# A 400-word clear between GpSimd's indirect sends, and two token rows for each result in the last round

## The chip, the cores and the metric

One core of one Trainium2 chip runs the kernel. Its engines have instruction queues of their own and meet at semaphores: TensorE (PE in the profile, PEld its weight loads), VectorE (DVE), ScalarE (ACT), GpSimd (POOL) and SyncE (SP), which here only starts transfers. The metric is the device time of one execution in microseconds, the median of several runs.

## The reference, cut to what matters

An attention block and a mixture-of-experts block over 8 batches of 512 tokens with 128 numbers each:

```python
x = x + layernorm(attention(layernorm(x)))        # one head of 128, causal
x = x + layernorm(ffn(layernorm(x)))
# ffn(x): a second attention (16 heads of 4, causal) with a residual, then
t = rmsnorm(x).reshape(-1, 128)                   # 4096 tokens
probs = softmax(t @ router_w)                     # 8 experts
vals, idx = top_k(probs, 2); w = vals / sum(vals)
y = sum over the two experts e of w_e * (silu(t @ w1[e]) * (t @ w3[e])) @ w2[e]
```

Each token goes to two of eight experts. The kernel computes only those two: it sorts the token rows by expert into a table in DRAM and takes tiles of 128 rows from it.

## The kernel before, in words

The work on a batch is cut into four stages: `a` (the first attention), `p` (the second one's projections and the preparation of its keys), `m` (its scores, in four groups of four heads) and `f` (its end, the router and the sending of the token rows). They run as a pipeline over the batches: iteration i has stage `a` of batch i, `p` of batch i - 1, `m` of i - 2 and `f` of i - 3. The iterations 3 to 7 hold all four stages (3 is written out, 4 to 7 are a loop); before and after them some stages are missing. The order of the steps on each engine is written out by hand in lists (`ORDER` for the full iterations, `TRAIL_ORDER`, `DRAIN_ORDER` and `LAST_ORDER` for iterations 8 to 10), and each engine goes through its list strictly in order.

**The routing round.** I call stage `f` of batch n round n. VectorE finds the top two experts of each token and, with a TensorE product that counts over the tokens, the row of the table for each (`f_rank`, whose last line, 1610, writes `place_u`). GpSimd has by then made the scaled token rows `m_row` (`f_t0`, `f_t1`, L1318). Then it sends them with eight indirect transfers `f_send0` to `f_send7` (L1326): 128 rows of 130 words each, to the rows that `place_u` names. Every one counts 16 on the semaphore `sent`. In the full iterations GpSimd's step `a_rrstd` (L1270, a power -1/2 of VectorE's variances) stands between `f_send5` and `f_send6`; VectorE's `p_rnorm` (L1389) waits for it. Behind `f_send7` the next iteration begins with `p_x1` (L1296, an addition that VectorE's `p_stats`, L1378, waits for).

Meanwhile TensorE makes the products for VectorE's maxima (`m_x`, `p_x`: L864 and the mask L868, reduced by L1397) and for ScalarE's exponentials (`m_e`: L884 and L889, read by L1194). TensorE, VectorE and ScalarE hand these over through semaphores that count up (`small_full`, `wide_full` and so on). Products of probabilities and values are L909, the transposes of the shifted queries L1010.

**The tile steps.** Each of the 71 tiles takes 128 rows of the table (SP loads them, L769), multiplies them by one expert's weights (L1084 to L1106) and leaves 128 rows of results (VectorE, L1734), which GpSimd sends to their places with an indirect transfer of its own (`send_result`, L1335). Step k of the tiles handles result k - 3. There are eight buffers, and `take_dest` of tile r + 3, which VectorE does ahead of result r, waits until result r - 5 has landed. The first 25 tile steps need only the rows of the first four batches; they are woven into iteration 10, beside round 7. In iteration 10 (`LAST_ORDER`) GpSimd's list mixes the eight sends of round 7 with the results.

Of the kernel before, what the change touches and what calls it, by code (L numbers as in the profile page):

```python
# [32 lines left out]
P = 128  # L33
# [49 lines left out]
        f_route0 f_route1 m_x3_8 a_p1 f_route2 f_route3 m_o0 m_x3_9 m_x3_10 m_cut3 m_shift3 f_at f_rank p_x0  # L83
        p_x1 p_x2 p_x3 p_x4 f_count p_x5 p_x6 p_x7 a_r p_x8 p_x9 a_rstat p_x10""",
    "POOL": """
        p_x1 a_rstd p_rstd p_rs a_ropeq a_ropek p_rope p_cut f_rs f_t0 p_slots f_t1 f_send0 f_send1 f_send2
        f_send3 f_send4 f_send5 a_rrstd f_send6 f_send7""",
    "SP": """
        p_rows""",
}  # L90
# [81 lines left out]
        m_o0 m_x3_9 m_x3_10 m_cut3 m_shift3 f_at f_rank p_x0 p_x1 p_x2 p_x3 p_x4 f_count p_x5 p_x6 p_x7 p_x8  # L172
        p_x9 p_x10""",
    "POOL": """
        p_x1 p_rstd p_rs p_rope p_cut f_rs f_t0 p_slots f_t1 f_send0 f_send1 f_send2 f_send3 f_send4 f_send5
        f_send6 f_send7""",
    "SP": """
        p_rows""",
}
# [16 lines left out]
        m_x2_10 m_cut2 m_x3_0 f_ms m_shift2 m_x3_1 m_x3_2 m_x3_3 m_x3_4 m_x3_5 m_x3_6 f_logits m_x3_7  # L196
        f_route0 f_route1 m_x3_8 f_route2 f_route3 m_o0 m_x3_9 m_x3_10 m_cut3 m_shift3 f_at f_rank f_count""",
    "POOL": """
        f_rs f_t0 f_t1 f_send0 f_send1 f_send2 f_send3 f_send4 f_send5 f_send6 f_send7""",
    "SP": """  # L200
        """,
}
# [12 lines left out]
        f_route1 f_route2 f_route3 f_at f_rank plan4 tile plan5 tile tile tile plan6 tile tile tile tile  # L215
        tile tile tile tile tile tile""",
    "POOL": """
        tile tile tile tile tile tile f_rs f_t0 f_t1 tile tile tile tile f_send0 f_send1 f_send2 tile f_send3 f_send4
        tile f_send5 f_send6 tile f_send7 tile tile tile tile tile tile tile tile tile tile tile tile""",
    "SP": """  # L220
        """,
}
# [3 lines left out]
LISTS = {"a": FILL_ORDER, "ap": SECOND_ORDER, "apm": LEAD_ORDER, "pmf": TRAIL_ORDER, "mf": DRAIN_ORDER, "f": LAST_ORDER}  # L226


def steps(stages, engine):
    return [s for s in LISTS.get(stages, ORDER)[engine].split() if s[0] in stages or s[:4] in ("warm", "tile", "plan")]  # L230


def is_max(job):
# [7 lines left out]
def jobs(stages):  # L241

    return [s for s in steps(stages, "PE") if "_e" not in s and s[:4] not in ("warm", "tile", "plan")]
# [23 lines left out]


DIFF_AT, SEL_AT, PLACE_AT, ROUTE_OPS = 12, 13, 21, 23

CREDIT = 1
N_FIRST, N_SECOND, N_CONSTS, N_WEIGHTS, N_FILLS = 4, 6, 13, 2 + NE, 6
# [42 lines left out]
def tile_step(k, body, begin=lambda first, count: None):  # L315


    if k in GROUPS:
        begin(k, GROUPS[k])
    body(Tile(0, k - 2))  # L320
# [35 lines left out]
def wait(eng, sem, value):  # L356

    if not (isinstance(value, int) and value <= 0):
        eng.wait_ge(sem, value)


def program(nc, x, wq_a, wk_a, wv_a, wo_a, g1, g2, w_down, wq_b, wk_b, wv_b, w_up, router_w,
            w1, w2, w3, cos_a, sin_a, cos_b, sin_b, ident_f, future, future_t, first_slot, region_at,
            full_tiles, tile_numbers, up_to, result_at, before, padding, out):
    with ExitStack() as ctx:
        def sb(name, shape, dt=F32):
            return ctx.enter_context(nc.sbuf_tensor(name, shape, dt))
# [4 lines left out]
        def sem(name):  # L372
            return ctx.enter_context(nc.semaphore(name))
# [26 lines left out]
        a_rstd = sb("a_rstd", [P, NT])  # L400
# [17 lines left out]
        p_rstd = sb("p_rstd", [P, NT])  # L418
# [3 lines left out]
        p_rs = sb("p_rs", [P, NT])  # L422
# [83 lines left out]
        masks_in = pT[:, 0, 0, 0:3 * P].rearrange("p (n k) -> p n k", n=3)  # L506
        future_in, future_t_in, before_in = (masks_in[:, n, :] for n in range(3))
        dest = sb("dest", [P, BUFS], U32)
        token_rows = nc.dram_tensor("token_rows", (NE * REGION + SPARE * P, ROW), F32).ap()
        tile_table = nc.dram_tensor("tile_table", (2, EARLY), U32).ap()  # L510
        result_rows = nc.dram_tensor("result_rows", (TOP * NTOK + (NE + SPARE) * P, D), F32).ap()
# [25 lines left out]
        kz_in = sem("kz_in")  # L537
        route = sem("route")
        sent = sem("sent")
        tables_done = sem("tables_done")  # L540
        tiles_placed = sem("tiles_placed")
        tiles_read = sem("tiles_read")
# [152 lines left out]
        def held(eng, sem_, value):  # L695


            value = value if isinstance(value, int) else eng.compute_val(value)
            eng.wait_ge(half_done, 1)
            wait(eng, sem_, value)  # L700

        @block.sync
        def _(sp):
# [24 lines left out]
            def body(stages, a, p, m, f, ring):  # L728
                for step in steps(stages, "SP"):
                    if step == "p_rows":  # L730


                        if first(p):
                            sp.wait_ge(fills, N_FILLS)
                        c = sp.compute_val(ring.count("p_k1"))
                        sp.wait_ge(half_done, 1)
                        sp.wait_ge(small_free[ring.bank("p_k1")], c)
                        for r in range(R):
                            sp.dma_start(kz[32 * r:32 * r + 32, p.parity, :, r, :],
                                         k_all[32 * r:32 * r + 32, :, :]).then_inc(kz_in, 16)  # L740
# [93 lines left out]
        def _(pe):  # L834
# [78 lines left out]

            def body(stages, a, p, m, f, ring):
                for step in steps(stages, "PE"):
                    if step[:4] == "warm":
                        keep_warm(int(step[4:] or 1))
# [349 lines left out]
        def _(pool):  # L1267
# [6 lines left out]
                pool.memset(words[:, lo:hi], 0.0).then_inc(fills, 1)  # L1274

            def body(stages, a, p, m, f, ring):
                for step in steps(stages, "POOL"):
                    if step == "tile":
                        tile_step(next(early), body_of_step)
                    elif step == "a_rstd":  # L1280
                        rsqrt(a_rstd[:, :], a_ve[:, :], S["a_vareps"], a.now, S["a_rstd"])
# [76 lines left out]
            clear_keys(0, KZ_FIRST)  # L1358
            pool.wait_ge(half_done, 1)
            iterations(pool, body)  # L1360
            for k in (*early, *range(EARLY, TILES + 3)):
                tile_step(k, body_of_step)
# [497 lines left out]
```

## Time and profile before

| | before |
|---|---|
| median of 3 runs | 749.51 us (748.33 to 750.65) |
| the profiled execution | 751.51 us, its span 749.7 |
| TensorE busy | 646.7 us, 86% of the span |
| VectorE, ScalarE busy | 513.1 us, 395.6 us |
| GpSimd busy | 347.3 us, 46%, 390 instructions |
| token sends (L1326) | 64, together 63.0 us, 984 ns each |
| result sends (L1335) | 71, together 70.0 us, 986 ns each |
| granted TensorE clock, mean | 0.951 |

An engine's share over the whole span says little here, as the stages differ. The chain that ended last goes back from the last instruction to what released each; "another core or an unknown queue" in it, and "remote" in the timeline, mark time for which the profile finds no releaser. The row of an indirect transfer on POOL is the time in which GpSimd makes its descriptors, not the transfer.

### The profile page before, as it was taken

The page shows a single profiled execution, that of the slowest core. Times are in us where ns is not written, and L with a number is a line of the kernel's source. Part 1 is how long each engine was busy: PE and PEld are TensorE (multiplying, and loading weights), DVE is VectorE, ACT ScalarE, POOL GpSimd, SP SyncE. Part 2 cuts the span into 40 slices and gives each one's busy share as a digit, 9 for nine tenths or more (in the row PEclk, how much of TensorE's full clock was granted, in tenths as well). Part 3 has the DMA queues.
Part 4 walks back from the last instruction along what each step waited for, and adds up shares of the span by engine and source line. Part 5 has one row for each costly group of instructions (what it writes and reads, how often), then busy time and mean ns, then how long its engine had stood idle before and what let it go on. Part 6 is the DMA issues. An engine that isn't in the chain of part 4 may idle for free.

```text
span 749.7 us, 15252 instructions
## 1 busy us (share of the span) xinstructions
PE 646.7 (86%) x4806; PEld 387.9 (52%) x4806; DVE 513.1 (68%) x1711; ACT 395.6 (53%) x794; POOL 347.3 (46%) x390
## 2 busy tenths in 40 slices
PE   8977799999999799979989997887796977999880
PEld 3434455566566556636645663554453644666550
DVE  7465866968868786876878775677754463457775
ACT  3234376576557556645746754464354544566661
POOL 4141281282665359157535913254014354566663
PEclk9999899999999999999999999899987988999995
DMA  6101001001001000100100010013211113234543
GB/s 173 57 0 29 1 1 29 2 1 29 30 2 25 26 8 2 36 22 2 29 22 8 2 40 20 2 29 111 89 29 33 41 58 90 75 111 132 149 125 94
DMA packets 40218, 33.10 MB, mean 44 GB/s; under 512 B 6673, under 2 KB 37329, under 8 KB 40129
## 3 DMA queue, kind: packets, MB, share of 16 engines
q1 hardware_dynamic: 35824, 23.23, 11.8%
q0 software_dynamic: 4320, 8.92, 3.5%
q8 instruction: 43, 0.70, 0.4%
q14 instruction: 31, 0.25, 0.1%
HBM read 16.92 MB, written 12.01 MB: 39 GB/s over the span
## 4 chain that ended last, share of the span: by engine, by line
PE 55%; DVE 20%; POOL 9%; issue 8%; ACT 3%; another core or an unknown queue 2%; SPq 1%; DMA 0%; DVEq 0%; POOLq 0%; ACTq 0%
PE wide L1090 8%; DVE nmax L1397 6%; PE small L864 6%; PE small L909 6%; PE wide L884 5%; PE small L896 3%; PE small L1106 3%; PE small L868 3%; PE small L930 2%; PE small L959 2%; PE wide L889 2%; PE small L1097 2%; DVE a_xn L1389 1%; PE small L952 1%
## 5 line engine op out<-in xcount | busy, mean ns | idle before, releaser
L1397 DVE TENSOR_REDUCE nmax<-small 128x1 f32<-128x512 f32 (+3 forms) x352 | 216.4, 636 | 64.7 <-PE small L868 52.2
L1194 ACT ACTIVATE pT<-wide 128x1024 f32<-128x1024 f32 x160 | 159.6, 1022 | 71.9 <-PE wide L889 53.8
L864 PE MATMUL small<-kz,qT 128*128 128x256 bf16 (+3 forms) x512 | 127.1, 310 | 24.7 <-DVE nmax L1397 20.2
L1326 POOL DMA_INDIRECT token_rows<-m_row,place_u x64 | 63.0, 984 | 118.7 <-DVE place_u L1610 89.8
L884 PE MATMUL wide<-qT,kz 128*128 128x512 bf16 (+3 forms) x512 | 99.1, 307 | 9.7 <-DVE qT L1547 8.5
L1335 POOL DMA_INDIRECT result_rows<-k_rows,dest x71 | 70.0, 986 | 62.2 <-issue 30.1
L868 PE MATMUL small<-future_sb,idb 128*128 128x128 bf16 (+2 forms) x352 | 87.9, 250 | 0.0
L909 PE MATMUL small<-pT,v_pad 128*5 128x512 f32 (+3 forms) x1024 | 80.5, 455 | 1.1 <-issue 1.0
L1090 PE MATMUL wide<-kz,a_qkv_sb 128*128 x142 | 75.6, 615 | 0.0
L864 PEld LDWEIGHTS small<-kz,qT 128*128 128x128 bf16 x512 | 44.2, 99 | 60.2 <-DVE nmax L1397 36.3
L884 PEld LDWEIGHTS wide<-qT,kz 128*128 128x128 bf16 x512 | 44.4, 100 | 43.9 <-issue 11.7
L1729 DVE TENSOR_TENSOR a_work<-a_work,wide 128x256 f32<-128x256 f32 x71 | 29.8, 420 | 53.1 <-ACT a_work L1226 46.2
L889 PE MATMUL wide<-future_T,idb 128*128 128x128 bf16 (+1 forms) x320 | 55.6, 256 | 0.0
L1270 POOL TENSOR_TENSOR a_rstd<-a_ve,neg_half 128x4 f32<-128x4 f32 x16 | 16.6, 1037 | 83.9 <-DVE a_ve L1385 83.0
L1126 ACT ACTIVATE oT_g<-small 128x512 f32<-128x512 f32 x32 | 19.0, 594 | 66.7 <-PE small L909 56.0
L909 PEld LDWEIGHTS small<-pT,v_pad 128*5 128x5 f32 x1024 | 24.9, 89 | 54.2 <-issue 46.0
L1226 ACT ACTIVATE a_work<-wide 128x256 f32<-128x256 f32 x71 | 27.3, 384 | 29.5 <-PE wide L1090 26.0
L1097 PEld LDWEIGHTS small<-idf,a_work 128*128 128x128 f32 x142 | 19.8, 144 | 44.4 <-issue 27.7
L1220 ACT ACTIVATE a_qkv_sb<-wide,g_sb 128x128 f32<-128x128 f32 x71 | 26.0, 367 | 27.7 <-PE wide L1084 14.7
L868 PEld LDWEIGHTS small<-future_sb,idb 128*128 128x128 bf16 x352 | 35.3, 100 | 3.9 <-issue 1.3
L839 PE MATMUL wide<-ones 128*128 128x512 bf16 x117 | 31.7, 409 | 1.1 <-DVE ones L1416 1.1
L1097 PE MATMUL small<-idf,a_work 128*128 128x128 f32 x142 | 28.2, 281 | 4.2 <-DVE a_work L1729 3.7
(248 smaller groups left out, 1271.2 us busy)
## 6 DMA issues: line engine op xcount, KB each, us to landing
a_qkv_sb<-token_rows SPq DMA_DIRECT2D x71, 65.0 KB
kz<-k_all SPq DMA_DIRECT2D x32, 128.0 KB, 2.4
x<-L_attn_x SPq DMA_DIRECT2D x8, 256.0 KB, 3.7
kz<-L_ffn_w SPq DMA_DIRECT2D x2, 1024.0 KB, 7.8
kz<-result_rows SPq DMA_DIRECT2D x16, 128.0 KB
out<-x SPq DMA_DIRECT2D x16, 128.0 KB
result_rows<-k_rows,dest POOLq DMA_INDIRECT x71
token_rows<-m_row,place_u POOLq DMA_INDIRECT x64
```

Source lines behind the costliest of these rows:

```text
L839: pe.matmul(wide[:, 1, T:2 * T], ones[:, :], ones[:, :].unsqueeze(1).to_broadcast([P, NT, P]), start=True, stop=True)
L864: pe.matmul(bank[:, at:at + keys], qT1[:, m.parity, g, tile * P:(tile + 1) * P], kz[:, m.parity, g, r, 0:keys], start=(r == r0), stop=Fals ...
L868: last = pe.matmul(diagonal, idb[:, :], future_sb[:, 0:heads, :], start=False, stop=True, skip_group_check=True)
L884: pe.matmul(bank[:, at:at + T - tile * P], kz[:, m.parity, g, r, tile * P:(tile + 1) * P], qT2[:, g % 2, tile * P:T], start=(at % T == 0), ...
L889: last = pe.matmul(diagonal, idb[:, :], future_T[:, 0:n, :] if n > 1 else future_T[:, 0, :], start=False, stop=True, skip_group_check=True)
L909: last = pe.matmul(bank[32 * r:32 * r + HD + 1, k * P:T], v_pad[:, m.parity, k, g * R + r, :], probs, start=(k == 0), stop=(k == NT - 1), ...
L1090: pe.matmul(wide[:, tile.half, 0:T], x_T[:, tile.half, :], w13[:, e, :], start=True, stop=True).then_inc(h_full, 1)
L1097: last = pe.transpose(small[:, tile.half, h * P:(h + 1) * P], hid[:, tile.half, h * P:(h + 1) * P], idf[:, :])
L1194: act.activation(pT[:, g % 2, s, :], wide[:, w % 2, :], ACT.Exp, scale=SCALE_B)\
L1326: pool.indirect_dma_start(token_rows[:, :], bass.IndirectOffsetOnAxis(ap=place_u[:, n, t:t + 1], axis=0), m_row[:, n, t, :], None).then_in ...
L1335: pool.indirect_dma_start(result_rows[:, :], bass.IndirectOffsetOnAxis(ap=dest[:, tile.buf:tile.buf + 1], axis=0), y_rows[:, tile.buf, :], ...
L1397: ins = dve.tensor_reduce(nmax[:, tile, g * R + r0:g * R + r0 + heads], bank[:, 0:heads * (tile + 1) * P].rearrange("p (h k) -> p h k", h= ...
```

## The change

In the lists of GpSimd a new step `pause` stands between the token sends: it clears a scratch of 400 words in each of the 128 partitions. In the full iterations `f_send5`, `a_rrstd` and `f_send6` follow each other without one. In iteration 10 there is a `pause` ahead of every token send and, from the first token send on, ahead of each of the next ten results, and the order changes from three token rows, a result, two, a result, two, a result, one, to two token rows ahead of each of four results. `held` lets the clear wait for the clear before it. Nothing else is changed.

```diff
     "POOL": """
-        p_x1 a_rstd p_rstd p_rs a_ropeq a_ropek p_rope p_cut f_rs f_t0 p_slots f_t1 f_send0 f_send1 f_send2
-        f_send3 f_send4 f_send5 a_rrstd f_send6 f_send7""",
+        p_x1 a_rstd p_rstd p_rs a_ropeq a_ropek p_rope p_cut f_rs f_t0 p_slots f_t1 f_send0 pause f_send1 pause f_send2
+        pause f_send3 pause f_send4 pause f_send5 a_rrstd f_send6 pause f_send7""",
...
-        p_x1 p_rstd p_rs p_rope p_cut f_rs f_t0 p_slots f_t1 f_send0 f_send1 f_send2 f_send3 f_send4 f_send5
-        f_send6 f_send7""",
+        p_x1 p_rstd p_rs p_rope p_cut f_rs f_t0 p_slots f_t1 f_send0 pause f_send1 pause f_send2 pause f_send3
+        pause f_send4 pause f_send5 pause f_send6 pause f_send7""",
...
-        f_rs f_t0 f_t1 f_send0 f_send1 f_send2 f_send3 f_send4 f_send5 f_send6 f_send7""",
+        f_rs f_t0 f_t1 f_send0 pause f_send1 pause f_send2 pause f_send3 pause f_send4 pause f_send5 pause
+        f_send6 f_send7""",
...
-        tile tile tile tile tile tile f_rs f_t0 f_t1 tile tile tile tile f_send0 f_send1 f_send2 tile f_send3 f_send4
-        tile f_send5 f_send6 tile f_send7 tile tile tile tile tile tile tile tile tile tile tile tile""",
+        tile tile tile tile tile tile f_rs f_t0 f_t1 tile tile tile tile pause f_send0 pause f_send1 pause tile
+        pause f_send2 pause f_send3 pause tile pause f_send4 pause f_send5 pause tile pause f_send6 pause f_send7
+        pause tile pause tile pause tile pause tile pause tile pause tile pause tile tile tile tile tile tile""",
...
+PAUSE, PAUSES = 400, 6
...
+        pause = sb("pause", [P, PAUSE])
...
+        paused = sem("paused")
...
+                    if step == "pause":
+
+                        held(pool, paused, PAUSES * f.n + pauses[0])
+                        pool.memset(pause[:, :], 0.0).then_inc(paused, 1)
+                        pauses[0] += 1
```

## Rows read from the trace of the kernel before

**Rows 1.** The page: the chain that ended last, by engine.

```profile
PE 55%; DVE 20%; POOL 9%; issue 8%; ACT 3%; another core or an unknown queue 2%; SPq 1%; DMA 0%; DVEq 0%; POOLq 0%; ACTq 0%
```

**Rows 2.** The chain that ended last, in order of time: start us, us, what.

```profile
197.96 0.55 another core or an unknown queue
...
258.75 1.39 another core or an unknown queue
...
306.46 2.27 PE small L909 x32
...
322.02 2.03 another core or an unknown queue
...
326.39 2.94 PE small L909 x32
...
329.33 1.65 PE small L1010 x4
...
388.33 1.42 another core or an unknown queue
...
451.65 2.01 another core or an unknown queue
...
616.05 7.21 another core or an unknown queue
```

**Rows 3.** Timeline of round 2: start us, us, engine, line, [idle before].

```profile
311.69 0.40 PE L1010 MATMUL small<-idb,q_rows 128*128 128x128 bf16 x4 [0.66 <-DVE q_rows L1543]
...
315.54 1.08 POOL L1326 DMA_INDIRECT token_rows<-m_row,place_u  x1 [14.79 <-DVE place_u L1610]
...
320.74 0.27 PE L868 MATMUL small<-future_sb,idb 128*128 128x256 bf16 x1
...
321.20 0.56 DVE L1397 TENSOR_REDUCE nmax<-small 128x1 f32<-128x384 f32 x1 [1.09 <-PE small L868]
...
321.99 0.96 POOL L1326 DMA_INDIRECT token_rows<-m_row,place_u  x1 [0.30 <-issue]
...
324.07 1.29 DVE L1397 TENSOR_REDUCE nmax<-small 128x2 f32<-128x512 f32 x2 [1.43 <-remote]
...
326.91 1.05 POOL L1270 TENSOR_TENSOR a_rstd<-a_ve,neg_half 128x4 f32<-128x4 f32 x1 [3.96 <-DVE a_ve L1385]
```

**Rows 4.** Windows (us, busy by engine, PEclk, DMA) and timeline, tile steps.

```profile
631.00:643.00 12.00, 12.00 (x70) 8.31 (x68) 5.64 (x29) 7.60 (x23) 6.92 (x8) 1.00 0.31 86
...
632.99 0.96 POOL L1335 DMA_INDIRECT result_rows<-k_rows,dest  x1 [0.68 <-issue]
```

**Rows 5.** Timeline of GpSimd at the start: its two long clears.

```profile
1.86 1.81 POOL L1274 MEMSET kz<- 128x2048 f32 x1
...
7.55 5.22 POOL L1274 MEMSET kz<- 128x6144 f32 x1 [1.21 <-DVE a_xn L1389]
```

**Rows 6.** Timeline of round 0, GpSimd and VectorE.

```profile
198.05 1.05 POOL L1270 TENSOR_TENSOR a_rstd<-a_ve,neg_half 128x4 f32<-128x4 f32 x1 [0.66 <-issue]
...
199.30 1.03 POOL L1326 DMA_INDIRECT token_rows<-m_row,place_u  x1 [0.20 <-issue]
...
200.30 1.32 DVE L1389 TENSOR_SCALAR a_xn<-a_xn,a_mv,a_rstd 128x128 f32<-128x128 f32 x4
...
201.84 1.26 POOL L1296 TENSOR_TENSOR x<-x,a_xn 128x512 f32 x1 [0.24 <-issue]
...
205.38 0.86 DVE L1378 BATCH_NORM_STATS2 p_st<-x 128x6 f32 x4
```

**Rows 7.** Timeline of round 7: token sends (POOL) and results (DVE).

```profile
607.55 0.96 POOL L1326 DMA_INDIRECT token_rows<-m_row,place_u  x1 [3.12 <-DVE place_u L1610]
...
620.18 0.96 POOL L1326 DMA_INDIRECT token_rows<-m_row,place_u  x1 [0.30 <-issue]
...
623.29 0.35 DVE L1734 TENSOR_SCALAR k_rows<-wide,a_qkv_sb 128x128 f32<-128x128 f32 x1 [7.24 <-remote]
...
635.16 0.34 DVE L1734 TENSOR_SCALAR k_rows<-wide,a_qkv_sb 128x128 f32<-128x128 f32 x1
```

More of the change, by code:

```diff
@@ L174 @@
     "POOL": """
-        p_x1 p_rstd p_rs p_rope p_cut f_rs f_t0 p_slots f_t1 f_send0 f_send1 f_send2 f_send3 f_send4 f_send5
-        f_send6 f_send7""",
+        p_x1 p_rstd p_rs p_rope p_cut f_rs f_t0 p_slots f_t1 f_send0 pause f_send1 pause f_send2 pause f_send3
+        pause f_send4 pause f_send5 pause f_send6 f_send7""",
     "SP": """
@@ L229, in steps @@
 def steps(stages, engine):
-    return [s for s in LISTS.get(stages, ORDER)[engine].split() if s[0] in stages or s[:4] in ("warm", "tile", "plan")]
+    return [s for s in LISTS.get(stages, ORDER)[engine].split() if s[0] in stages or s[:4] in ("warm", "tile", "plan", "paus")]
 def is_max(job):
@@ L1276, in body @@
             def body(stages, a, p, m, f, ring):
+                pauses = [0]
                 for step in steps(stages, "POOL"):
-                    if step == "tile":
+                    if step == "pause":
+                        held(pool, paused, PAUSES * f.n + pauses[0])
+                        pool.memset(pause[:, :], 0.0).then_inc(paused, 1)
+                        pauses[0] += 1
+                    elif step == "tile":
                         tile_step(next(early), body_of_step)
```

## The prediction

> **What bounds the kernel now.** I read the page's chain first. TensorE and VectorE hold three quarters of it, and 2% of the span, 15 us, goes to "another core or an unknown queue" [rows 1]. One core runs here, so this is time in which an engine waited although the work it waits for had been recorded as done. The chain in order of time says where it lies: six pieces, 0.55, 1.39, 2.03, 1.42, 2.01 and 7.21 us, 14.6 us together [rows 2]. All six stand in or right behind a train of GpSimd's token sends: rounds 0 to 4 (batches 0 to 4) and round 7, the last one. Rounds 5 and 6 have none.
>
> Round 2 shows what happens in such a piece [rows 3]. The first send starts at 315.54, the sixth at 321.99 and ends at 322.95. TensorE's last product for VectorE's next maximum is recorded as done at 321.01 (320.74 + 0.27), yet VectorE starts on it at 324.07, after 1.43 us of waiting marked "remote"; the maximum before it waited 1.09 us for a product of L868 as well. So TensorE's increments arrive late while sends follow each other closely, and the wait is over 1.1 us after the last send ends. I call this the hold-up. Sends are 1.26 us apart there: 0.96 us each and a gap of 0.30 [rows 3].
>
> The counterpart is the stretch of the tile steps. From 631 to 643 us GpSimd also sends without end, but at 0.96 + 0.68 = 1.64 us apart, and TensorE is busy 12.00 of 12.00 us at the full clock (1.00, which is 2.4 GHz) [rows 4]. No hold-up is seen at that spacing. Which of the two rows the changed sends resemble decides the sum.
>
> **The change part by part.** *A clear.* GpSimd's two long clears take 1.81 us for 2048 words and 5.22 for 6144 [rows 5]: 0.83 ns a word and 0.1 us fixed, so 400 words cost 0.44 us. There are 61 of them in the program (six in each of rounds 0 to 4, seven, six and 18 in the last three), 27 us of GpSimd. What is queued behind a clear is the next send. The clear's own wait is on the clear before it, which ended a whole send earlier; I cost it at nothing, and if it were not covered it would add to the spacing.
>
> *The new spacing.* Behind a compute instruction GpSimd starts a send after 0.20 us, as the one at 199.30 [rows 6], in place of 0.30 behind a send. So one period becomes 0.96 + 0.44 + 0.20 = 1.60, with a few hundredths between a send and the clear 1.62; bounds are 1.60 and 1.77 (if the gap of 0.30 stays beside the 0.44 and a send behind a compute instruction takes 1.03, as that one does [rows 6]). I take 1.62, as each part has its own row. That is within 0.02 of the spacing that goes without a hold-up [rows 4], so I take it that the hold-up goes.
>
> *Rounds 1 to 4.* What goes is VectorE's 1.09 + 1.43 = 2.5 us [rows 3] less some 0.3 that it would wait for TensorE anyway: 2.2. What is late next is a_rrstd, which stands behind the sixth send. That send now ends at 315.54 + 1.08 + 5 x 1.62 = 324.7 where it ended at 322.95. a_rrstd was started at 326.91 after 3.96 us of waiting for VectorE [rows 3]; with 2.2 gone VectorE is ready at 324.7 too. So the longer train just fits and I take 2.0 a round, 8.0 for four. Bounds: 2.5 if nothing else appears, 1.4 if the spacing is 1.75 and GpSimd comes last by 0.6.
>
> *Rounds 2 and 4 once more.* Behind a_rrstd come sends 6 and 7, again close together, and there the chain has L1010 for 1.65 us [rows 2], where the same four products take 0.40 [rows 3]; just ahead the 32 products of L909 take 2.94 in place of 2.27 [rows 2]. That is 1.25 + 0.67 = 1.92 more than elsewhere. Now a clear stands between these two sends. I take 1.5 for each of the two rounds, 3.0; bounds 0 and 1.92.
>
> *Round 0.* The hold-up is 0.55 [rows 2]. Here VectorE is early: a_rrstd started at 198.05, and now it must wait for the sixth send, 5 x 0.36 = 1.8 us less the 0.66 that GpSimd idled ahead of it: 1.1 us more. It would end at 200.2, and the instruction that needs it, VectorE's L1389, started at 200.30 [rows 6], so this is covered by VectorE's own queue. x1's addition behind the last send moves from 201.84 by 1.1 + 0.36 to 203.3 and ends at 204.6; its reader started at 205.38 [rows 6]. I take 0.3; bounds -0.5 and 0.55.
>
> *Rounds 5 and 6.* No unknown piece lies on the chain there [rows 2]; longer trains end before anybody asks for them, so 0; if that cover were gone, 7 x 0.36 = 2.5 us would be lost once.
>
> *Round 7.* The piece is 7.21 us [rows 2], but not all comes back, because the slower sends hold the tile steps up in another way. VectorE's result r stands behind take_dest of tile r + 3, which waits until result r - 5 has landed. The new list sends token, token, result in turn: S0 S1 R7 S2 S3 R8 S4 S5 R9 S6 S7 R10 R11. With the first at 607.55 [rows 7], R11 starts 12 x 1.62 us later, at 627.0, and lands some 2.1 later (sixth send at 321.99, everything released at 324.07 [rows 3]), at 629.1. Result 16 follows then; today it comes at 635.16, six results behind the one at 623.29 that ends the hold-up [rows 7]. That is 6.0; at a spacing of 1.70 it is 5.1. I take 5.0. Bounds: 7.2 if GpSimd doesn't come last, 2 if the tile steps restart badly. From there on TensorE sets the pace [rows 4] and the gain stays. The other half of the edit (two tokens, not three, ahead of the first result) only moves R7 one slot forward, which is in this working.
>
> *The sum.* 0.3 + 8.0 + 3.0 + 0 + 5.0 = 16.3 us. The profiled execution has 751.51 us with a span of 749.7; less 16.3 it is 735.2. The median of the runs shown, 749.51, lies 2.0 lower, so **733 us**. With all upper bounds 0.55 + 10 + 3.84 + 7.2 = 21.6, which gives 728; with all lower ones -0.5 + 5.6 + 0 + 2 = 7.1, 742.
>
> *A rule that speaks against it.* GpSimd's clears and VectorE's work run at the same time now; the rows have no clear beside VectorE's maxima, only sends beside four SBUF instructions that took 1.32 us [rows 6]. The Trainium skill, SBUF — State Buffer, section "SBUF: two separate sides", says that GpSimd and VectorE share one pair of ports under a lock, so that a VectorE instruction in a mode with two ports waits for a whole GpSimd instruction. By that rule the clears could give the third rival below, 746; by the rows alone, where VectorE mostly reads PSUM, they cost nothing.
>
> **The rivals.** *The hold-up lasts as long as the train (slower).* In round 2 it ended 1.1 us after the last send [rows 3], in round 7 at 623.29, 2.1 us after the last one's end [rows 7]: both fit a hold-up that any train makes and that ends with it. Then the longer train makes a longer one: 5 x 0.36 = 1.8 us in rounds 0 to 4 (9.0, less 0.7 of cover in round 0) and 10 x 0.36 = 3.6 in round 7, together 11.9: 761. Against it is the stretch at 1.64 us [rows 4]. It decides from the point where 1.62 is still too close. 0.12.
>
> *Half a cure.* The sends wait for nothing, and the rounds have more increments per us than the tile steps; the hold-up shrinks and doesn't go, and half the sum is left, 8.1 us: 741. 0.15.
>
> *The clears hold VectorE up.* Six clears of 0.44 in each of five rounds, all on VectorE's path, cost 13.1 of the 16.3: 746. For it: they fall where VectorE is on the chain. Against it: the instructions there read PSUM (the maxima of rows 3). 0.05.
>
> *No effect.* The unknown pieces come from something else that falls at the same time (TensorE's instruction supply, say), and the longer trains hide in VectorE's and TensorE's queues: 749 to 751. Against it: five rounds show a piece each at the same place. 0.07.
>
> **How the numbers follow.** My forecast gets 0.61, with a range of its own from 727 to 742. Faster is the forecast, half a cure and the locked clears, 0.81; same is no effect, 0.07; slower is the first rival, 0.12. A difference under 0.3%, 2.2 us, is no change for this measurement. From 727 to 747 the forecast, half a cure and the locked clears are held, and what is left out is the last two rivals.
>
> **What would show it.** In the profile after: clears of about 0.44 us and sends 1.6 us apart; no "unknown" pieces on the chain in rounds 1 to 4; L1010 near 0.4 and L909 near 2.3 behind a_rrstd in rounds 2 and 4; the a_rrstd of these rounds started by either GpSimd or VectorE with under 0.5 us of waiting; in round 7 results without a break of 7 us and a shorter one, some 3 to 4 us, ahead of result 15, where GpSimd is last. Wrong would be the forecast if the pieces stand there as before or longer, if VectorE's maxima grow by the length of a clear, or if GpSimd's queue becomes what a_rrstd waits for by more than a microsecond.

## The result, and the profile after

The changed kernel takes 738.16 us (median of 9 runs, 734.13 to 743.19), the kernel before took 750.68 us beside it (10 runs). The ratio is 0.9839 with an interval of 0.9811 to 0.9867: 12.1 us faster. The profiled execution has 739.85 us, its span is 738.0 in place of 749.7, 11.7 us less.

The page's chain by engine, after:

```profile
PE 51%; DVE 22%; POOL 12%; issue 10%; ACT 2%; SPq 1%; DMA 0%; DVEq 0%; POOLq 0%; ACTq 0%
```

"Another core or an unknown queue", 2% in [rows 1], is gone, and GpSimd has grown by 3 points. How much of VectorE's waiting that was, one group of its maxima tells: 352 instructions, their busy time, and the idle time ahead of them with what ended it. Before, and then after:

```profile
L1397 DVE TENSOR_REDUCE nmax<-small 128x1 f32<-128x512 f32 (+3 forms) x352 | 216.4, 636 | 64.7 <-PE small L868 52.2 <-remote 9.2 <-DVE sel_before L1614 0.5
```

```profile
L1412 DVE TENSOR_REDUCE nmax<-small 128x1 f32<-128x512 f32 (+3 forms) x352 | 216.3, 636 | 51.0 <-PE small L877 47.3 <-issue 0.3 <-DVE a_kT_sb L1654 0.2
```

The page's 9.2 us of VectorE's waiting marked remote are gone, and the maxima themselves are as long as they were. Round 2 in the timeline after, which answers to [rows 3]:

```profile
315.17 1.08 POOL L1341 DMA_INDIRECT token_rows<-m_row,place_u  x1 [14.80 <-DVE place_u L1625]
316.25 0.45 POOL L1291 MEMSET pause<- 128x400 f32 x1
316.87 0.97 POOL L1341 DMA_INDIRECT token_rows<-m_row,place_u  x1 [0.17 <-POOL pause L1291]
...
321.11 1.28 DVE L1412 TENSOR_REDUCE nmax<-small 128x2 f32<-128x512 f32 x2
...
322.31 0.86 DVE L1393 BATCH_NORM_STATS2 a_st<-a_xn 128x6 f32<-128x128 f32 x4
322.58 0.45 POOL L1291 MEMSET pause<- 128x400 f32 x1
322.99 2.34 PE L918 MATMUL small<-pT,v_pad 128*5 128x512 f32 x32
323.19 0.97 POOL L1341 DMA_INDIRECT token_rows<-m_row,place_u  x1 [0.17 <-issue]
324.18 1.06 POOL L1279 TENSOR_TENSOR a_rstd<-a_ve,neg_half 128x4 f32<-128x4 f32 x1
325.40 0.40 PE L1019 MATMUL small<-idb,q_rows 128*128 128x128 bf16 x4
```

A clear takes 0.45 us, the next send starts 0.17 later, and sends are 1.58 us apart. The maximum that stood 1.43 us for a late increment starts at 321.11 with no wait. `a_rrstd` (now L1279) starts at 324.18, right behind the sixth send, 9.01 us after the first one; before it was 11.37 (326.91 - 315.54). VectorE does not wait for it in rounds 1 to 4.

L918 takes 2.34 us, where L909 in its place took 3.01 before, and L1019 takes 0.40. Before, L1010 took 0.40 as well: the 1.65 that [rows 2] shows is a step of the chain, which counts on until VectorE takes the products at 331.00. The timeline of round 2 before, with a window of it (us, busy by engine, granted clock, DMA):

```profile
326.32 3.01 PE L909 MATMUL small<-pT,v_pad 128*5 128x512 f32 x32
...
329.26 0.40 PE L1010 MATMUL small<-idb,q_rows 128*128 128x128 bf16 x4
...
331.00 0.42 DVE L1547 COPY qT<-small 128x512 bf16<-128x512 bf16 x1 [1.10 <-PE small L1010]
```

```profile
324.30:327.70 3.40, 2.88 (x15) 0.95 (x19) 3.00 (x12) 1.66 (x2) 0.79 (x1) 0.50 0.02 5
```

So L909 was long because the granted clock was 0.50, which is 1.2 GHz, from 324.3 to 327.7. It fell while TensorE waited 1.85 us for the late maximum (until 324.82), and was back before send 6 starts at 328.16. After the change the clock is 1.00 all through round 2.

Where the 11.7 us lie can be read from the first token send of each round (timeline of GpSimd, us), as everything between two of them is one iteration. The last column is the time at 1.2 GHz in it, summed from the granted clock of stretches of 1 us:

| stretch | before | after | difference | at 1.2 GHz, before and after |
|---|---|---|---|---|
| start to round 0 | 189.86 | 191.16 | +1.30 | 6.8, 10.2 |
| round 0 to 1 | 61.77 | 62.06 | +0.29 | 0, 0 |
| round 1 to 2 | 63.91 | 61.95 | -1.96 | 0, 0 |
| round 2 to 3 | 65.66 | 61.95 | -3.71 | 3.4, 0 |
| round 3 to 4 | 63.94 | 61.96 | -1.98 | 0, 0 |
| round 4 to 5 | 64.99 | 63.94 | -1.05 | 10.3, 10.2 |
| round 5 to 6 | 58.41 | 55.12 | -3.29 | 12.1, 8.6 |
| round 6 to 7 | 39.01 | 39.19 | +0.18 | 8.4, 8.5 |
| round 7 to the end | 142.1 | 140.7 | -1.5 | 32.9, 31.4 |

Round 2 to 3 shows what 3.4 us at the lower clock are worth: before, it took 1.7 us more than the rounds beside it (63.91 and 63.94). So the hold-up itself is worth 2.0 us in each of rounds 1 to 3, and the clock 1.7 in round 2. Four other stretches ask for an explanation. The first lies ahead of the first clear (192.4). The windows of 88 to 92 us, before and then after (us, busy by engine, granted clock, DMA), show a clock at half rate in most of it after the change:

```profile
88.00:92.00 4.00, 2.75 (x21) 2.04 (x22) 3.93 (x15) 0.86 (x2) 1.03 (x1) 1.00 0.01 2
```

```profile
88.00:92.00 4.00, 2.98 (x14) 2.22 (x15) 3.01 (x10) 0.60 (x1) 1.03 (x1) 0.60 0.01 2
```

The granted clock is 1.00 (2.4 GHz) there before and 0.60 on the mean after, that is at 1.2 GHz for most of the stretch. It is not the change's doing, as no clear has run yet, and a later kernel that is the same up to iteration 10 (the one with a second clear there) reaches round 0 at 189.50.

Round 4 to 5 shows a stop of GpSimd in iteration 8, ahead of its own work, and the DMA queues of 480 to 484 us show what moved in it:

```profile
479.23 1.16 POOL L679 TENSOR_TENSOR p_t<-p_t,part 128x512 f32<-128x512 f32 x1
483.01 0.61 POOL L681 CAST part<-p_t 128x512 bf16<-128x512 f32 x1 [2.63 <-issue]
```

```profile
q14 instruction: 2, 0.02, 1.3%
```

The profile names nothing that GpSimd waits for in these 2.63 us. One of the two pieces of instructions moves in the stop, at 481.3, and one just behind it. Before, there is no such stop, and no piece moves at that place.

Round 5 is quicker by 3.29 us, although the chain before had no unknown piece in it. VectorE had a late increment there all the same (timeline before):

```profile
518.64 0.69 DVE L1397 TENSOR_REDUCE nmax<-small 128x4 f32<-128x512 f32 x1 [2.46 <-remote]
520.08 0.69 DVE L1397 TENSOR_REDUCE nmax<-small 128x1 f32<-128x512 f32 x1 [0.43 <-remote]
```

Both are gone after, and so are 3.5 us at 1.2 GHz; how the 3.29 us divide between the two, no run here shows.

Round 7 has changed most in form and little in sum. Its timeline after, beside [rows 7]:

```profile
597.33 0.97 POOL L1341 DMA_INDIRECT token_rows<-m_row,place_u  x1 [2.76 <-DVE place_u L1625]
...
610.02 0.24 DVE L1730 CAST a_qkv_sb<-small 1x92 uint32<-1x92 f32 x1 [3.99 <-remote]
...
614.53 0.35 DVE L1749 TENSOR_SCALAR k_rows<-wide,a_qkv_sb 128x128 f32<-128x128 f32 x1 [1.39 <-remote]
...
620.87 0.34 DVE L1749 TENSOR_SCALAR k_rows<-wide,a_qkv_sb 128x128 f32<-128x128 f32 x1
...
625.45 0.96 POOL L1350 DMA_INDIRECT result_rows<-k_rows,dest  x1 [0.31 <-issue]
626.72 0.96 POOL L1350 DMA_INDIRECT result_rows<-k_rows,dest  x1 [0.30 <-issue]
627.98 0.96 POOL L1350 DMA_INDIRECT result_rows<-k_rows,dest  x1 [0.30 <-issue]
...
631.33 0.38 ACT L1235 ACTIVATE a_work<-wide 128x256 f32<-128x256 f32 x1 [1.81 <-remote]
```

The wait of 7.24 us has become one of 3.99 and one of 1.39: the hold-up is smaller and not gone. Result 16 comes 23.54 us after the round's first send (620.87 - 597.33) where it was 27.61 (635.16 - 607.55), so 4.1 us are won by then. Behind the last clear, which ends at 624.0, GpSimd has fallen behind and sends four results 1.27 us apart, and ScalarE waits 1.81 us for a late increment. At the end 1.5 us are left.

### The profile page after: what moved, and what is told of

It is laid out like the page before. It is cut to its first block, busy times and chain, and to the rows that moved or that the text cites. A ratio compares the mean times of both kernels' runs of the same rounds, so it can differ in the third digit from the quotient of the medians.

```text
span 738.0 us, 15395 instructions
## 1 busy us (share of the span) xinstructions
PE 647.2 (88%) x4806; PEld 388.8 (53%) x4806; DVE 514.9 (70%) x1711; ACT 395.4 (54%) x794; POOL 374.9 (51%) x450
## 4 chain that ended last, share of the span: by engine, by line
PE 51%; DVE 22%; POOL 12%; issue 10%; ACT 2%; SPq 1%; DMA 0%; DVEq 0%; POOLq 0%; ACTq 0%
PE wide L1099 8%; DVE nmax L1412 6%; PE small L873 5%; PE small L918 5%; PE wide L893 5%; PE small L905 4%; PE small L1115 3%; PE small L939 2%; PE small L1106 2%; PE small L877 2%; PE wide L898 2%; DVE a_xn L1404 2%; POOL token_rows L1341 2%; PE wide L1115 2%; PE small L968 2%
## 5 line engine op out<-in xcount | busy, mean ns | idle before, releaser
L1412 DVE TENSOR_REDUCE nmax<-small 128x1 f32<-128x512 f32 (+3 forms) x352 | 216.3, 636 | 51.0 <-PE small L877 47.3
L893 PE MATMUL wide<-qT,kz 128*128 128x512 bf16 (+3 forms) x512 | 99.2, 307 | 10.2 <-DVE qT L1562 9.8
L918 PE MATMUL small<-pT,v_pad 128*5 128x512 f32 (+3 forms) x1024 | 79.2, 450 | 0.3 <-issue 0.3
L918 PEld LDWEIGHTS small<-pT,v_pad 128*5 128x5 f32 x1024 | 24.7, 89 | 51.9 <-issue 44.1
L1279 POOL TENSOR_TENSOR a_rstd<-a_ve,neg_half 128x4 f32<-128x4 f32 x16 | 16.6, 1038 | 64.8 <-DVE a_ve L1400 64.3
L1229 ACT ACTIVATE a_qkv_sb<-wide,g_sb 128x128 f32<-128x128 f32 x71 | 26.1, 367 | 25.5 <-PE wide L1093 11.9
```

The source lines that it names most:

```text
L893: pe.matmul(bank[:, at:at + T - tile * P], kz[:, m.parity, g, r, tile * P:(tile + 1) * P], qT2[:, g % 2, tile * P:T], start=(at % T == 0), ...
L918: last = pe.matmul(bank[32 * r:32 * r + HD + 1, k * P:T], v_pad[:, m.parity, k, g * R + r, :], probs, start=(k == 0), stop=(k == NT - 1), ...
L1412: ins = dve.tensor_reduce(nmax[:, tile, g * R + r0:g * R + r0 + heads], bank[:, 0:heads * (tile + 1) * P].rearrange("p (h k) -> p h k", h= ...
```

## The experiments

My theory after the result: the hold-up belongs to the spacing of GpSimd's indirect sends; the gain came from rounds 1 to 5, was cut by the stop in iteration 8, and round 7 kept little because of close sends behind its clears. Rivals: the split that the prediction gave (5.0 us from round 7); that the clears help by themselves, or by moving sends away from the maxima; that something else makes the gaps in round 7.

**Clears in rounds 0 to 4 alone.** The lists of iterations 8 to 10 are those of before; against the kernel before:

```diff
-        f_send0 f_send1 f_send2
-        f_send3 f_send4 f_send5 a_rrstd f_send6 f_send7""",
+        f_send0 pause f_send1 pause f_send2
+        pause f_send3 pause f_send4 pause f_send5 a_rrstd f_send6 pause f_send7""",
```

> Clears only in the lists of the iterations with all four stages (rounds 0 to 4); iterations 8 to 10 have the lists of the kernel before. By the theory that the hold-up of rounds 1 to 4 goes with the spacing of 1.6 us and that round 7 kept little (trace after: 1.97, 3.78, 1.92 and 4.2 us gained in rounds 1 to 4, 1.3 in round 7), this is 11 to 12 us faster than before, ratio 0.984 to 0.986, about the time of the whole change. By the split of the prediction (11.3 in the rounds 0 to 4, 5.0 in round 7) the whole change would owe a third of its gain to round 7, and this kernel would have two thirds of the gain measured, 8 us, ratio 0.989. In its trace VectorE's 7.24 us of waiting marked remote in round 7 must be back.

742.29 us against 751.03, ratio 0.9887 (0.9857 to 0.9918): 8.5 us faster. I had expected 11 to 12, and this alone would speak for the prediction's split. The trace says otherwise: what is missing against the whole change stands mostly in round 5, whose wait is back beside that of round 7.

```profile
507.52 0.69 DVE L1410 TENSOR_REDUCE nmax<-small 128x4 f32<-128x512 f32 x1 [2.50 <-remote]
...
611.87 0.35 DVE L1747 TENSOR_SCALAR k_rows<-wide,a_qkv_sb 128x128 f32<-128x128 f32 x1 [7.29 <-remote]
```

Rounds 5 to 6 take 58.17 us here, as before (58.41), and 55.12 with the change; round 7 to the end takes 142.5, as before. I had left round 5 out of my expectation, as I had in the prediction. By its span alone this trace would mislead: it has 738.6 us, the change 738.0. It lacks 6.8 us at 1.2 GHz that the change has in round 4 to 5 (62.05 us in place of 63.94), and it reaches round 0 at 189.21.

**Clears in iteration 10 alone.** The other lists are those of before, and the clears count from zero; against the change:

```diff
-                        held(pool, paused, PAUSES * f.n + pauses[0])
+                        held(pool, paused, pauses[0])
```

> Clears and the new order only in iteration 10 (round 7); rounds 0 to 6 as before. By the theory that the shifts of the trace after give (result 16 is 3.9 us earlier, and 2.6 us of it are given back at tiles 25 and 26, where four results are sent 1.27 us apart), the gain is 1 to 2 us, ratio 0.997 to 0.999. By the prediction's step 5.0 us, ratio 0.993. If the gap at tiles 25 and 26 had another cause than the close sends (clock, register loads), it may be absent here, and the gain is 3 to 4 us.

750.40 us, ratio 0.9985 (0.9957 to 1.0012): 1.1 us by the ratio, not told from nothing. 5.0 is outside the interval. The first of the two waits that the change has in round 7 is there, the second (1.39 us) is not. Behind the last clear, which ends at 637.0, VectorE has two:

```profile
622.90 0.24 DVE L1729 CAST a_qkv_sb<-small 1x92 uint32<-1x92 f32 x1 [3.87 <-remote]
...
641.45 0.35 DVE L1748 TENSOR_SCALAR k_rows<-wide,a_qkv_sb 128x128 f32<-128x128 f32 x1 [1.75 <-remote]
...
644.37 0.35 DVE L1748 TENSOR_SCALAR k_rows<-wide,a_qkv_sb 128x128 f32<-128x128 f32 x1 [1.38 <-remote]
```

**Clears ahead of the other results too**, up to tile step 49; against the change:

```diff
-        pause tile pause tile tile tile tile tile tile"""
+        pause tile pause tile pause tile pause tile pause tile pause tile pause tile"""
...
             for k in (*early, *range(EARLY, TILES + 3)):
+                if k < PAUSED_TILES:
+                    held(pool, paused, PAUSES * 7 + 23 + k - EARLY)
+                    pool.memset(pause[:, :], 0.0).then_inc(paused, 1)
                 tile_step(k, body_of_step)
```

> The change as it is, and a clear ahead of the other results too, up to tile step 49. By the theory that GpSimd, 2.6 us behind after round 7, sends four results 1.27 us apart when the clears end and that these make the hold-up at 627 to 631 us, the results then go 1.58 us apart, ScalarE's wait of 1.81 us marked remote at 631.33 is gone, and the kernel is 2 to 2.9 us faster than the change, ratio to before 0.980. By the rival that tile 25 waits for something else (its register loads, its rows), the gap of about 4 us stays, and the ratio is 0.984 or a little more, as the clears only add work.

735.31 us, ratio 0.9790 (0.9755 to 0.9825). The close sends behind the clears are gone, and so is ScalarE's wait:

```profile
625.39 0.96 POOL L1350 DMA_INDIRECT result_rows<-k_rows,dest  x1 [0.17 <-POOL pause L1291]
626.36 0.45 POOL L1291 MEMSET pause<- 128x400 f32 x1
626.97 0.96 POOL L1350 DMA_INDIRECT result_rows<-k_rows,dest  x1 [0.16 <-POOL pause L1291]
```

From round 7's first send to the end it takes 138.4 us where the change takes 140.7: 2.3 us, within the 2 to 2.9 that were expected. So the gap behind the clears was made by the close sends.

**The same clears in one lump.** In rounds 0 to 4 five of the six clears stand together behind the first send; against the kernel with clears in rounds 0 to 4 alone:

```diff
-        f_send0 pause f_send1 pause f_send2
-        pause f_send3 pause f_send4 pause f_send5 a_rrstd f_send6 pause f_send7""",
+        f_send0 pause pause pause pause pause f_send1 f_send2
+        f_send3 f_send4 f_send5 a_rrstd f_send6 pause f_send7""",
```

> As the kernel with clears in rounds 0 to 4 alone, but five of the six clears of a round stand together behind the first send, and sends 2 to 6 follow each other with none between; the sixth send ends when it does in the change. By the theory of the spacing the hold-up stays, about as long as before, and now ends 1 to 2 us later: VectorE waits 2 to 3 us marked remote in rounds 0 to 4, ratio 0.995 to 1.010. By the rival that the clears help by moving the sends away from the maxima that waited, or by themselves, the gain is that of the kernel with spread clears, ratio near 0.985.

752.21 us, ratio 1.0028 (1.0003 to 1.0052), against 0.9887 with the clears spread. As many clears, and the sixth send ends when it did; only the sends' spacing differs. VectorE's late increments are gone in rounds 0 to 4 but for one of 0.33 us, and ScalarE's have grown: before it waited 1.17 to 2.96 us beside the first six sends, now it waits 5.25 to 5.94 in rounds 0, 1, 3 and 4. In round 3:

```profile
392.03 0.96 POOL L1339 DMA_INDIRECT token_rows<-m_row,place_u  x1 [0.30 <-issue]
393.29 0.96 POOL L1339 DMA_INDIRECT token_rows<-m_row,place_u  x1 [0.30 <-issue]
```

```profile
397.02 0.60 ACT L1133 ACTIVATE oT_g<-small 128x512 f32<-128x512 f32 x1 [5.34 <-remote]
```

I had named VectorE as the one that waits; it is whoever needs an increment of TensorE behind the close sends. That the clears help by themselves has fallen, and so has the rival that later sends are enough, as sends 2 to 5 start later here than in the change, and the hold-up came with them.

**Shorter clears**, in rounds 0 to 4 alone, one run each: `PAUSE` of 100 and of 200 words.

> Clears in rounds 0 to 4 alone, of 100 words in place of 400: a clear of about 0.18 us, sends 1.33 us apart (1.26 without a clear, 1.58 with 400 words). If the hold-up needs the sends to come faster than some work behind them is done, and 1.33 is still too fast, VectorE's waits marked remote stay in rounds 1 to 4, near 1 us where 1.43 stood, and the round takes 63 us or more from one first send to the next. If any compute instruction between two sends is enough, they are gone and a round takes 61.95 us as with 400 words.

> As the one before with 200 words: a clear of 0.27 us, sends 1.42 us apart. If lateness grows by a fixed amount a send and 1.58 is just enough (a hold-up is still there at 1.58 in round 7), a shorter hold-up remains, with VectorE waiting under 1 us marked remote in rounds 1 to 4, rounds of 62 to 63 us. If any instruction between is enough, none, and 61.95 us.

757.14 and 750.84 us, with 755.31 for the kernel before beside them. Each is a single run, and the nine runs of the change lie up to 9 us apart, so these times decide little and the traces are read. The maximum of round 2 that waits, with 100 and with 200 words:

```profile
325.60 1.29 DVE L1410 TENSOR_REDUCE nmax<-small 128x2 f32<-128x512 f32 x2 [2.17 <-remote]
```

```profile
324.49 1.40 DVE L1410 TENSOR_REDUCE nmax<-small 128x2 f32<-128x512 f32 x2 [0.78 <-remote]
```

| words cleared | spacing us | that maximum waits us | round 2 to 3, us |
|---|---|---|---|
| none | 1.26 | 1.43 | 65.66 |
| 100 | 1.33 | 2.17 | 64.62 |
| 200 | 1.40 | 0.78 | 63.33 |
| 400 | 1.58 | 0 | 61.95 |

The 65.66 holds 3.4 us at 1.2 GHz and the other three none; the rounds before without any take 63.91 and 63.94. So an instruction between two sends is not enough: 100 words cure nothing. The spacing counts, and 1.40 is half a cure. (Waits of 0.15 to 1.2 us of VectorE marked remote, far from any train, stand in all the kernels that ran with these two and in the later ones, much the same in each.)

**One transfer at a time, no clear.** In rounds 0 to 4 each send but the seventh, which has `a_rrstd` ahead of it, waits until the one before it has landed.

```diff
-                        held(pool, paused, PAUSES * f.n + pauses[0])
-                        pool.memset(pause[:, :], 0.0).then_inc(paused, 1)
                         pauses[0] += 1
+                        landed = pauses[0] + (pauses[0] == PAUSES)
+                        held(pool, sent, 16 * TOP * NT * f.n + 16 * landed)
```

> No clear; in rounds 0 to 4 GpSimd waits after each send until the transfer has landed (some 2.1 us after its start), so that only one transfer is ever under way and sends are 2.2 to 2.5 us apart. By the theory of the spacing no hold-up is left in rounds 0 to 4, with no clear in the kernel; but the sixth send ends 3 to 4 us later than in the change, so GpSimd comes last for a_rrstd by some 3 us, and rounds take 64 to 65 us, near those of before: 749 us. By the rival that the clear itself (its traffic, its hold on GpSimd's memory port) is what helps, the waits marked remote are back.

794.99 us. No hold-up is left in rounds 0 to 4, with no clear in the kernel; that part held. The size did not: I had 749. Sends are mostly 3.1 us apart, as each lands 2.3 to 4.4 us after its start and GpSimd needs 0.7 more, and `a_rrstd` comes 8.91 us late for VectorE in round 2. The rounds take 70.7 to 76.6 us, the first four of them with 10.2 us at 1.2 GHz each:

```profile
337.25 0.96 POOL L1339 DMA_INDIRECT token_rows<-m_row,place_u  x1 [2.09 <-DMA token_rows<-m_row,place_u]
```

```profile
353.74 1.28 DVE L1402 TENSOR_SCALAR a_xn<-a_xn,a_mv,a_rstd 128x128 f32<-128x128 f32 x4 [8.91 <-POOL a_rstd L1277]
```

**Round 7 at 2.2 us and at 1.64 us.** First a second clear of 200 words behind each one in iteration 10 alone; then, on the kernel with clears ahead of the other results, clears of 468 words there.

```diff
+                        if stages == "f":
+                            held(pool, paused, PAUSES * f.n + pauses[0])
+                            pool.memset(pause[:, 0:200], 0.0).then_inc(paused, 1)
+                            pauses[0] += 1
```

```diff
-                        pool.memset(pause[:, :], 0.0).then_inc(paused, 1)
+                        pool.memset(pause[:, 0:PAUSE if stages == "f" else 400], 0.0).then_inc(paused, 1)
```

> The change, with a second clear of 200 words behind each clear of 400 in iteration 10 alone: sends some 1.9 us apart in round 7. By the theory that 1.58 us is still too close beside the tile steps, VectorE's 3.99 and 1.39 us marked remote at 610 and 614 us are gone; GpSimd is further behind instead (10 results at 1.9 where TensorE makes one in 1.63), so result 16 is no earlier than in the change within 1 us, and more close sends follow. By the rival that the hold-up left in round 7 is made by SyncE's eight padding transfers, which stand at the same time, the two waits stay as long as they are.

> As the kernel with clears ahead of the other results too, but in iteration 10 a clear has 468 words, so that sends come 1.64 us apart in round 7. At 1.58 VectorE waited 3.99 and 1.39 us marked remote there, at 1.85 to 2.25 not at all. If 1.64 is already enough (the tile steps after round 7 run at 1.63 without any), the two waits go, up to 3 us come back, ratio to before 0.975 to 0.977. If the load of the transfers and not a threshold decides, the waits only shrink, and GpSimd's longer queue takes the rest: no change, 0.979.

The first took 750.90 us in its one run, the second 737.21 us against 754.98, ratio 0.9758 (0.9731 to 0.9784). The clears of 468 words put sends 1.63 to 1.64 us apart. In neither has VectorE or ScalarE a wait marked remote up to the last clear of iteration 10 (close sends behind it make one of 3.21 us in the first), so the hold-up of 3.99 and 1.39 us was one of spacing, and SyncE's padding transfers, which are still there, do not make it. What takes its place is GpSimd. With 468 words `take_dest` waits for a result to land, just ahead of result 15:

```profile
614.43 0.97 POOL L1350 DMA_INDIRECT result_rows<-k_rows,dest  x1 [0.17 <-POOL pause L1291]
615.11 0.15 DVE L1741 COPY a_qkv_sb<-a_qkv_sb 128x1 f32<-128x1 f32 x1 [3.64 <-DMA result_rows<-k_rows,dest]
```

With the second clear the same instruction waits 5.29 and 5.88 us, as sends come mostly 2.2 to 2.3 us apart and not 1.9, and result 16 comes 30.44 us after the round's first send, 6.9 later than in the change, where I had allowed 1. With 468 words result 16 comes after 22.40 us, 1.1 earlier than in the change, but result 30 after 48.40, where the kernel with 400 words that it is made from has 47.97. So between 1.58 and 1.64 us the hold-up is exchanged for GpSimd's queue, and nothing is won that can be told.

**Half the waits.** On the kernel with clears ahead of the other results, two halves of 400 16-bit words are cleared in turn, and only every second clear waits for those before it. GpSimd's loop is shorter.

```diff
-                        held(pool, paused, PAUSES * f.n + pauses[0])
-                        pool.memset(pause[:, :], 0.0).then_inc(paused, 1)
+                        n = pauses[0] % 2
+                        if n == 0:
+                            held(pool, paused, PAUSES * f.n + pauses[0])
+                        pool.memset(pause[:, n, :], 0.0).then_inc(paused, 1)
```

> As the kernel with clears ahead of the other results too, but the scratch is two halves of 400 16-bit words that are cleared in turn, so that only every second clear waits: GpSimd's code of the loop is shorter by a dozen waits with their register work. In every trace with clears in the loop GpSimd stands still 2.5 to 2.8 us in iteration 8 (ahead of the cast at 483.01 in the change) while its instruction queue moves two pieces; in the kernels with no clears in the loop it doesn't. If the length of the loop's code alone sets that, the stall may go, and the kernel is up to 3.5 us faster than with all waits, ratio to before 0.975; if the stall hangs on where the pieces lie, it may stay, 0.979. If a clear of 16-bit words takes half the time, sends come 1.36 us apart and the waits marked remote are back, ratio 0.99.

733.81 us against 754.98, ratio 0.9719 (0.9693 to 0.9745); the change itself, beside it, 740.86. Its five runs (732.76 to 735.40) lie below all six of the change (736.65 to 741.78). They have the clears ahead of the other results too, which the change lacks. The stop in iteration 8 is gone, and the clear is as long as that of 32-bit words:

```profile
477.17 1.16 POOL L679 TENSOR_TENSOR p_t<-p_t,part 128x512 f32<-128x512 f32 x1
478.46 0.61 POOL L681 CAST part<-p_t 128x512 bf16<-128x512 f32 x1
```

```profile
315.08 0.45 POOL L1293 MEMSET pause<- 128x400 bf16 x1
```

Round 4 to 5 takes 60.09 us where the change takes 63.94. The stop is half of these 3.85 us: the kernel with clears in rounds 0 to 4 alone has it too (2.48 us) and takes 62.05, with 3.4 us at 1.2 GHz in the stretch, as many as this one, where the change has 10.2. By these traces the stop is worth 2.0 us and the lower clock of the change's trace 1.9. This is the quickest version, and it beats both the kernel before and the change.

**The change once more**, for that comparison.

> The change itself, beside the two others on the same chip, so that they can be compared: ratio to before 0.984 as measured; the hold-up behind the last clear (ScalarE 1.81 us at 631 us) is there again.

740.86 us, ratio 0.9798 (0.9770 to 0.9826), as before within the intervals. Of the hold-up behind the last clear only 0.38 us of ScalarE's waiting are marked remote in this trace, where I expected 1.81; VectorE's waits in round 7 are 4.12, 2.15 and 0.71 us instead, and the end comes 141.6 us after the round's first send.

## Why the prediction was right, and where not

The direction was right, and so was the main step: the hold-up belongs to close sends and not to the train's length (a lump of as many clears brings it back; 11.9 us were forecast for the first rival, and the longer trains cost none). The time, 738.16 us, is 5 above the 733 and inside the range, nearer to the 741 of half a cure. The sum was 16.3 us and 11.7 came, and by steps it fits in some and misses in others. That the total comes so near is in part luck: round 5 gave 3.3 us that the sum had at 0, and round 7 lacked 3.5.

*The clear and the spacing:* 0.44 and 1.62 forecast, 0.45 and 1.58 measured. `a_rrstd` starts within 0.1 us of the sixth send's end, as forecast. There are 60 clears and not 61, as the list of iteration 8 has six, none between `f_send6` and `f_send7`. (What the range leaves out is the first and the last rival, not the last two.)

*Rounds 1 and 3:* 2.0 forecast, 1.96 and 1.98 measured.

*Rounds 2 and 4:* 3.5 forecast, 3.71 and 1.05 measured. In round 2 the number came and the reason given did not. I had read L909's 2.94 us and L1010's 1.65 in the chain as the work of sends 6 and 7. L909 was slowed by the clock, which was at 0.50 until 327.7, ahead of send 6; by its end round 2 was 1.2 us behind round 1 (329.33 is 5.26 us after the maximum started at 324.07; in round 1 it was 4.06). Only the other 0.6 of the 1.77 us between the two rounds came with the late L1010. What gave the time back is mostly the clock, which now stays at 1.00, and that goes with the hold-up being gone. All seven kernels with 400-word clears spread over rounds 0 to 4 have none at 1.2 GHz from round 0 to round 4; the lump, which has a clear between sends 6 and 7 as well, has 3.4 us in three of these four rounds. The clock does not always fall with such a wait: in round 1 before TensorE waited 1.83 us and it stayed at 1.00. What the clear between sends 6 and 7 does alone was not tried.

In round 4 the gain is short by 2.5 us. GpSimd's stop in iteration 8 is 2.0 of them: I had counted what the new instructions cost where they run, and not that the engine can stop behind the loop that they lengthen. Nor did the clock give anything back in this stretch, which has 10.3 us at 1.2 GHz before and 10.2 after; the kernel with clears in rounds 0 to 4 alone, which has the stop but 3.4 us, is 2.9 us quicker there than the kernel before.

*Round 0:* 0.3 forecast, -0.3 measured. The cover that I named was too short: VectorE now waits 0.37 us for `a_rrstd`, where I had its queue cover the delay.

*Rounds 5 and 6:* 0 forecast, 3.29 and -0.18 measured. The failed reasoning is "no unknown piece lies on the chain there, so 0". The chain had gone another way; VectorE's 2.46 and 0.43 us marked remote stood in the timeline, and the clock fell there for 3.5 us longer than after.

*Round 7:* 5.0 forecast, 1.5 kept; the term that was mis-sized most. Two statements in it failed. "I take it that the hold-up goes" held for six sends in a row but not for round 7: at 1.58 us 3.99 and 1.39 us of waiting are left, and they go at 1.64. I had called 0.02 us from [rows 4] near enough. "From there on TensorE sets the pace and the gain stays" left out that GpSimd is behind when the clears end and catches up with sends 1.27 us apart: 2.3 us, which come back when the clears go on. The gap ahead of result 15, where GpSimd is last, was forecast at 3 to 4 us; it does not stand in the change, where VectorE waits elsewhere, and stands at 3.64 us where the hold-up is gone.

*The rest* is 1.3 us lost ahead of round 0, where 3.4 us more ran at 1.2 GHz. Together: 0.6 (round 0), 2.5 (round 4), -3.3 (round 5), 0.2 (round 6), 3.5 (round 7), 1.3 (clock), -0.2 (rounds 1 to 3) make the 4.6 us between the sums.

*The locked clears* have fallen: the maxima take 216.3 us in place of 216.4, and VectorE's statistics at 322.31, with a clear from 322.58 to 323.03 beside them, take 0.86 us, as the same four instructions do in the trace before, at 325.27. The Trainium skill, SBUF — State Buffer, section "Who interferes with whom", says that the reduction never contends on this chip and that other VectorE instructions do so only in modes with two ports or with two inputs in SBUF; for the reductions and the statistics these rows agree.

*Half a cure* describes round 7, and the kernel with 200 words. What holds TensorE's increments up, which resource and why 1.58 us is enough in one place and not in another, no run here shows; the traces show only that the engines that wait for them start late while indirect sends follow each other closely.

## What to carry to other kernels

Where engines wait for work that the trace shows as done, look for GpSimd's indirect sends close together at that time, and space them with a short instruction; find the spacing by trying several, and let the spacing go on until GpSimd has caught up, or the catching up makes the next train. Sum such waits from the timeline of each engine, as the chain shows only those that it passes, and look at the granted clock behind them: here 3.4 us at 1.2 GHz cost 1.7 us, beside 2.0 for a hold-up. A step of the chain lasts until the next engine takes over, so compare it with another step and not with a row of the timeline. Instructions added to a loop can be paid for behind it as well: look at the engine's first stops there, and save waits that come with them.

## What the runs showed of the hardware that was not expected

- GpSimd's stop for instructions in iteration 8, 2.48 to 2.77 us, stands in all nine traces with six clears and six waits a round in the loop, and in none without clears in the loop (before, clears in iteration 10 alone, waits for the landing alone), nor with half the waits. A piece of instructions moves in each of these stops, but the instruction queue moves as many pieces in all before as after (31 each, 32 with half the waits). That the stop goes with the length of the loop's code is the likely reading; the length itself was not tried alone.
- A clear of 400 16-bit words takes GpSimd 0.45 us, as one of 400 32-bit words does: it goes by elements. The Trainium skill, VectorE: DVE Perf Modes, section "Zero memsets can be issued as uint32 (trn2)", says the same of VectorE's clears.
- An indirect send of 128 rows lands 2.3 to 2.7 us after its start, and 3.1 to 4.4 in 4 of 25 cases (chain of the kernel with one transfer at a time), so waiting for each costs twice the time of a send spaced at 1.58.
- In round 2 before the granted clock fell to 0.50 for 3.4 us while TensorE waited 1.85 us, and the round took 1.7 us more than its neighbours. So what a late increment costs can go beyond the wait itself.
